# ScalarE makes the first graph's masks in a four-layer graph network; four loads or steps stand at other places

**Profile.** One profiled execution on the slowest core, in us unless ns is written; L12 is line 12 of the kernel. 1 busy time (PEld: TensorE's weight loads), 2 busy tenths in 40 slices (PEclk: granted clock), 3 DMA queues, 4 the chain that ended last, 5 costly groups with the idle time before them and its releaser, 6 DMA issues. The chain is left out here.

```text
span 3992.5 us, 99953 instructions
## 1 busy us (share of the span) xinstructions
PE 3864.2 (97%) x39008; PEld 3368.9 (84%) x39008; DVE 3062.9 (77%) x6268; ACT 2681.3 (67%) x5110; POOL 1823.4 (46%) x1365
## 2 busy tenths in 40 slices
PE   7999999999998999999999999997999999999998
PEld 5788888888886998889898989896888888888886
DVE  6788888888877776566666666665788888888888
ACT  5898998998996322233333333332999998998997
POOL 8648548548541111166666666665123123123121
PEclk9999999999998999999999999998999999999999
DMA  5324324323322112033333333333333333433320
GB/s 142 82 74 105 96 75 105 98 76 102 91 60 67 43 43 84 30 108 100 94 97 97 95 97 94 97 109 120 82 90 94 94 92 93 100 87 91 94 76 28
DMA packets 191972, 349.85 MB, mean 88 GB/s; under 512 B 29713, under 2 KB 133521, under 8 KB 191505
## 3 DMA queue, kind: packets, MB, share of 16 engines
q1 hardware_dynamic: 187856, 339.13, 30.3%
q10 hardware_dynamic: 3648, 4.33, 0.4%
HBM read 200.75 MB, written 41.94 MB: 61 GB/s over the span
## 5 line engine op out<-in xcount | busy, mean ns | idle before, releaser
L745 DVE CUSTOM_DVE_ANT_0 l_probs<-l_scores,l_penalty 128x1024 f32<-128x1024 f32 x1024 | 1238.5, 1218 | 59.8 <-PE l_turned L572 41.4
L928 ACT ACTIVATE l_probs<-l_probs,l_row_min 128x1024 f32<-128x1024 f32 x1024 | 1187.1, 1159 | 58.1 <-DVE l_row_min L745 41.1
L572 PE MATMUL l_turned<-shared_ident,l_probs 128*128 128x128 f32 x8192 | 1088.5, 275 | 15.1 <-DVE l_probs_t L721 7.9
L572 PEld LDWEIGHTS l_turned<-shared_ident,l_probs 128*128 128x128 f32 x8192 | 921.5, 141 | 183.1 <-issue 99.6
L721 ACT COPY l_probs_t<-l_turned 128x512 f32<-128x512 f32 x1536 | 848.7, 589 | 74.1 <-PE l_turned L572 72.3
L551 PE MATMUL l_scores<-l_k_stack,l_q_stack 96*128 96x512 f32 x2048 | 704.1, 431 | 28.8 <-DVE l_row_min L745 14.7
L1473 POOL TENSOR_SCALAR l_penalty<-shared_part_low 128x1024 f32<-128x1024 int32 x128 | 467.6, 3653 | 364.9 <-DVE l_row_min L1661 286.0
L591 PE MATMUL l_summed<-l_probs_t,l_values 128*32 128x128 f32 x16384 | 500.3, 274 | 1.5 <-ACT l_probs_t L721 1.5
L721 DVE COPY l_probs_t<-l_turned 128x512 f32<-128x512 f32 x512 | 352.2, 688 | 183.8 <-PE l_turned L572 180.4
L1612 ACT ACTIVATE l_probs<-l_probs,l_row_min 128x1024 f32<-128x1024 f32 x128 | 147.5, 1152 | 500.4 <-DVE l_row_min L1661 500.4
L122 POOL TENSOR_SCALAR l_moments<-l_moments 128x1 f32<-128x1 f32 x256 | 77.4, 302 | 885.1 <-DVE l_moments L117 884.5
(11 more groups left out here) (219 smaller groups left out, 7924.6 us busy)
## 6 DMA issues: line engine op xcount, KB each, us to landing
l_penalty<-adj SPq DMA_DIRECT2D x128, 512.0 KB, 3.7
shared_part_low<-adj SPq DMA_DIRECT2D x128, 512.0 KB, 3.8
l_k_stack<-shared_part_high SPq DMA_DIRECT2D x256, 128.0 KB, 2.4
l_q_stack<-shared_part_high SPq DMA_DIRECT2D x240, 128.0 KB, 2.4
l_k_stack<-shared_part_low SPq DMA_DIRECT2D x128, 128.0 KB, 2.4
shared_part_high<-after SPq DMA_DIRECT2D x16, 1024.0 KB, 7.0
after<-l_result SPq DMA_DIRECT2D x128, 128.0 KB, 3.7
l_q_stack<-shared_part_low SPq DMA_DIRECT2D x120, 128.0 KB, 2.4
```

The lines of the kernel that those rows point to most:

```text
L572: op = nc.tensor.transpose(turned[half % 2][:, j * P:(j + 1) * P], probs[:, item % RING, k * P:(k + 1) * P], ident[:])
L745: nc.vector.tensor_tensor_reduce(out=probs[:, item % RING, :], in0=scores[item % 2][:], in1=penalty[:, tile, :], scale=1.0, scalar=3.0e38, ...
L928: nc.scalar.activation(probs[:, item % RING, :], probs[:, item % RING, :], ACT.Exp, bias=row_min[:, head:head + 1], scale=-1.0, accum_out= ...
```

**Starting point.**

- median of 3 runs: 3996.89 us (3995.15 to 3997.66)
- the profiled execution: 3994.6 us, its span 3992.5 us
- mean granted TensorE clock: 0.988
- TensorE (PE) busy: 3864.2 us, 97%
- VectorE (DVE) busy: 3062.9 us, 77%
- ScalarE (ACT) busy: 2681.3 us, 67%
- GpSimd (POOL) busy: 1823.4 us, 46%

**Computes.**

```python
# layer 0 (adj is both the mask and the edge attribute), 8 heads of 32
nx = ln(x, ln1_g, ln1_b)
q, k, v = nx @ wq + bq, nx @ wk + bk, nx @ wv + bv
bias = where(adj > 0, 0.1 * adj * adj, -inf)
attn = softmax(q @ k.T / sqrt(32) + bias)
x1 = x + (attn @ v) @ wo + bo
x = x1 + gelu(ln(x1, ln2_g, ln2_b) @ w1 + b1) @ w2 + b2
# layers 1 and 2, one head of 256
w = softmax(where(adj == 0, -inf, (x @ Wq) @ (x @ Wk).T / 16))
x = ln(x + (w @ (x @ Wv)) @ Wo + bo, gamma, beta)
# layer 3, 8 heads of 32
attn = softmax(where(adj == 0, -inf, q @ k.T / sqrt(32)))
x = ln(x + (attn @ v) @ Wo + bo, gamma, beta)
```

**Change tried.**

- For the first graph (`g == 0`), GpSimd no longer makes the mask. ScalarE makes it with one activation per tile, `Relu(MASK - MASK * adj)`, in the place after its fourth exponential of a pass. It waits for GpSimd's scaled copy (`s_value`), and GpSimd waits for the mask (`s_first_mask`) before it takes the difference.
- The penalties of tile 0 are made in pass -8 and not -10, and wait until all eight tiles of the first input are normed.
- The identity is loaded after the second tile of x, not after the eighth.
- In the MLP the one-head weights are loaded in round 2 and not 6; the load of the first graph's input for the one-head layers stands in round 4 and not 6.
- In the one-head layers the load of layer 3's weights stands one step earlier (120, not 121), the four steps that split them stand one step later (124 to 127, not 123 to 126), and TensorE's product of the value bias with the output weights stands in the third of these (126, not 123).

```diff
--- before.py
+++ after.py
@@ -238,7 +238,7 @@
 def penalty_tile(unit):
 
     if unit < HALF:
-        if unit == FIRST_UNIT + 2:
+        if unit == FIRST_UNIT + HALF:
             return 0
         return unit + HALF if 0 < unit + HALF < TILES else None
     g, t = divmod(unit - TILES - 1, UNITS)
@@ -319,6 +319,8 @@
         s_out = [m.sem(f"out{i}") for i in range(OUT_RING)]
         if pre_norm:
             s_const, s_exponent = m.sem("const"), m.sem("exponent")
+            mask = m.sb("mask", [P, 1])
+            s_mask_filled, s_first_mask = m.sem("mask_filled"), m.sem("first_mask")
             s_columns, s_raw_first, s_raw_second, s_spreads = (m.sem("columns"), m.sem("raw_first"),
                                                                m.sem("raw_second"), m.sem("spreads"))
             s_gain_q, s_w_high, s_w_low = m.sem("gain_q"), m.sem("w_high"), m.sem("w_low")
@@ -454,7 +456,8 @@
                 if pre_norm:
                     for n in range(INPUT_RING):
                         load_x(n)
-                    sp.dma_start(ident[:], packed["ident"]).then_inc(s_const, 16)
+                        if n == 1:
+                            sp.dma_start(ident[:], packed["ident"]).then_inc(s_const, 16)
                 for t in range(TILES):
                     load_adj(0, t)
                 for p in passes:
@@ -488,17 +491,24 @@
                         if n:
 
                             pool.wait_ge(s_penalty, n)
+                        else:
+
+                            pool.wait_ge(s_normed, TILES)
                         nc.gpsimd.tensor_scalar(edge[:], adj, 0.1 ** 0.5, 0.0, ALU.mult, ALU.add).then_inc(s_value, 1)
                         pool.wait_ge(s_value, n + 1)
                         nc.gpsimd.tensor_tensor(edge[:], edge[:], edge[:], ALU.mult).then_inc(s_squared, 1)
                         pool.wait_ge(s_squared, n + 1)
-
-                        nc.gpsimd.tensor_scalar(penalty[:, t, :], adj, 1.0, 1.0, ALU.min,
-                                                ALU.subtract).then_inc(s_absent, 1)
-                        pool.wait_ge(s_absent, n + 1)
-                        nc.gpsimd.tensor_scalar(penalty[:, t, :], penalty[:, t, :], -MASK, 0.0, ALU.mult,
-                                                ALU.add).then_inc(s_mask, 1)
-                        pool.wait_ge(s_mask, n + 1)
+                        if g == 0:
+
+                            pool.wait_ge(s_first_mask, n + 1)
+                        else:
+
+                            nc.gpsimd.tensor_scalar(penalty[:, t, :], adj, 1.0, 1.0, ALU.min,
+                                                    ALU.subtract).then_inc(s_absent, 1)
+                            pool.wait_ge(s_absent, n - TILES + 1)
+                            nc.gpsimd.tensor_scalar(penalty[:, t, :], penalty[:, t, :], -MASK, 0.0, ALU.mult,
+                                                    ALU.add).then_inc(s_mask, 1)
+                            pool.wait_ge(s_mask, n - TILES + 1)
                         nc.gpsimd.tensor_tensor(penalty[:, t, :], penalty[:, t, :], edge[:],
                                                 ALU.subtract).then_inc(s_penalty, 1)
                     else:
@@ -510,6 +520,7 @@
                     inverse_deviation(nc, pool, moments[:, n % TILES, 1:2], exponent[:, 0:1], s_shifted, n, s_deviation)
 
                 if pre_norm:
+                    nc.gpsimd.memset(mask[:], MASK).then_inc(s_mask_filled, 1)
                     nc.gpsimd.memset(exponent[:], -0.5).then_inc(s_exponent, 1)
                     pool.wait_ge(s_exponent, 1)
                 for p in passes:
@@ -967,6 +978,16 @@
                                              bias=bias[:, group:group + 1]).then_inc(s_rounded, 1)
                     else:
                         nc.scalar.copy(to, source).then_inc(s_rounded, 1)
+
+                def make_mask(n):
+
+                    if n is None or not pre_norm or n >= TILES:
+                        return
+                    if n == 0:
+                        act.wait_ge(s_mask_filled, 1)
+                    act.wait_ge(s_value, n + 1)
+                    nc.scalar.activation(penalty[:, n, :], penalty[:, n, :].bitcast(I32), ACT.Relu,
+                                         bias=mask[:], scale=-MASK).then_inc(s_first_mask, 1)
 
                 if pre_norm:
                     nc.scalar.dma_start(weights.columns[:], column(packed["columns"]),
@@ -1003,6 +1024,7 @@
                     copy_half(act, nc.scalar.copy, half, s_copied_act)
                     exponential(item + 2)
                     round_side(second_work(p))
+                    make_mask(penalty_tile(p - 1))
                     if first_work(p) == first_queries:
                         move(act, first_queries)
 
@@ -1063,11 +1085,12 @@
                             sp.wait_ge(s_sum, (h - 1) * TILES + i + 1)
                             sp.dma_start(view(out_dram, h - 1)[:, i, :], x_sb[(h - 1) % 2][:, i, :]
                                          ).then_inc(s_out, 16)
-                    if h == BATCH - 2:
+                    if h == 2:
                         for layer, w in enumerate(single_packs):
                             sp.dma_start(single_raw[layer][:], matrices(w["matrices"])).then_inc(s_single, 16)
                             sp.dma_start(single.spreads[layer][:].rearrange("p v n -> p (v n)"),
                                          spread(w["spreads"])).then_inc(s_single, 16)
+                    if h == 4:
 
                         sp.wait_ge(s_w_low, DIM_TILES)
                         sp.dma_start(shared.place(shared.part_high, F32, DIM), view(out_dram, 0)
@@ -1367,8 +1390,8 @@
 
 
 
-            load_step = TILES * (ROUNDS - 1) + 1 if attend else None
-            make_steps = range(load_step + 2, load_step + 2 + len(coming_raw)) if attend else range(0)
+            load_step = TILES * (ROUNDS - 1) if attend else None
+            make_steps = range(load_step + 4, load_step + 4 + len(coming_raw)) if attend else range(0)
             side_banks = [side] if attend else [*scores, side]
 
             def parity(h):
@@ -1583,7 +1606,7 @@
                             weigh(step - 2)
                         for unit in units_of(step, 1):
                             side_product(*unit)
-                        if attend and step == make_steps[0]:
+                        if attend and step == make_steps[2]:
 
                             pe.wait_ge(s_spread_v, 1)
                             pe.wait_ge(s_side_free, UNITS * len(prepared))
```

**Estimate beforehand.** TensorE, 97% busy, was taken to bound the kernel, so only its starved stretches could give time. Start 3, first graph 9 less 2.5 for ScalarE, one-head layers 3.5, MLP nothing: 13 us gained, 3984 us, range 3977 to 3992.

**Outcome.** The edit saved 0.50% of the run time.

The kernel after takes 3976.07 us (median of 6 launches, 3973.07 to 3978.41) against 3996.02 us (6 launches, 3992.69 to 3998.03). The ratio is 0.9950 with a 95% interval of 0.9938 to 0.9963: faster by 20 us, where the interval spans 15 to 25. The range of the prediction ended at 3977, so it missed by 1 us, on the fast side, and the expected gain of 13 us was two thirds of the real one.

A forecast was written before the change was run, and what follows sets the result against it.

The forecast's parts named there:

- The MLP's loads were waited for by nobody: nothing.: MLP: moving the loads of the one-head weights and next layers' input gives no time, as nobody waited for them.
- TensorE's wait for the spread value bias: End of the one-head layers: TensorE's 3.4 us wait goes, the product standing two steps behind it; counted as 3.5 us.
- the clock in the first graph: Graph 0's stretch against graph 1's: TensorE clock 0.91 against 1.00, about 4 us lost, beside 5.8 us more idle time.
- The first graph, priced at 9 us of gain in the late units: First graph: without its two mask instructions GpSimd makes the next input's deviations in time; 9 us back.
- The masks' price of 2 to 3 us, spread over five units: First graph: ScalarE gets about 1.15 us more in each of five units, with about half a microsecond slack; 2 to 3 us lost.
- The start: Kernel start: earlier identity some 1.5 us, quieter layer norm 2 to 3, part lost to masks before the first exponential; 3 us kept.
- The way to a slower kernel that the prediction named: First graph: GpSimd holds ScalarE at masks in five units, 17 us, masks cost 6, deviations stay late; 4012 us; slower 0.05.

**Why the time fell by 20 us, and why the prediction said 13.**

The kernel became 20 us faster because TensorE no longer starves at three places. With both changes at the first graph alone it was 7.5 us faster (3995.88 to 3988.35 us), with the MLP's loads moved alone 5.0 us (3995.32 to 3990.31), with the end of the one-head layers changed alone 7.0 us (3995.32 to 3988.32); the sum is 19.5. Each part has an interval some 7 to 9 us wide, so that the sum comes this close to 20 is partly luck. The largest single cause within the first graph are ScalarE's masks (4.8 us alone), and the largest that the prediction missed is the MLP.

**"The MLP's loads were waited for by nobody: nothing." This step failed.** It was said of the loads of the one-head weights, moved from the MLP's round 6 to its round 2. The loads themselves had no reader near them, but the input of the last graph was issued behind their 3.8 MB on the same queue. It landed after 13.4 us where its kind takes 5.4. VectorE stood 5.91 us in front of it, and TensorE 3.91 us in front of VectorE. With the same loads issued behind that input, in the same microseconds, the wait was gone and the kernel 6.6 us faster. The prediction asked who reads the moved data, and not who stands behind it in the queue. At its new place in round 2 the same wait is 2.2 us long and its delay mostly caught up in the next round.

**TensorE's wait for the spread value bias, priced at 3.4 us: right mechanism, too small.** The product of the value bias waited 3.4 us for VectorE, and with the product two steps later the step was 5.9 us shorter (12.42 to 6.51 us between two row minima; 6.54 with this part alone); in two other traces with the wait in place the step took 13.6 and 13.7 us. The other 2.5 us are the clock and the product itself: in the 3.3 us behind the wait the granted clock was 0.55, the product took 1.78 us instead of 1.03, and the first score matmuls behind it were issued 0.43 us apart instead of 0.23. The MLP's wait shows the same: 3.91 us of standing still, and 5.5 us of the two rounds' length. There the granted clock was 0.50 in the 2.9 us behind the wait: of the two levels, 2.4 GHz and 1.2 GHz, TensorE ran mostly at the lower one for some 3 us behind each of these waits, where up to the wait it had run without a gap at 1.00. The prediction had counted the clock in the first graph, and left it out here.

**The first graph, priced at 9 us of gain in the late units: about right.** GpSimd was late with the deviations for the layer norm of the next graph since it needed 10.3 us per penalty tile; without its two mask instructions all three waits of VectorE (2.20, 2.99, 2.97 us) went, and the stretch with 545 matmuls fell from 54.9 to 44.3 us. But 54.9 was a long one: in the three other traces with this code the same stretch took 51.7, 51.8 and 52.3 us, at a granted clock of 0.93 and not 0.91. So the gain of these units is 7 to 11 us, by trace.

**The masks' price of 2 to 3 us, spread over five units: the size was near, the place wrong.** It is paid in the first two units, 3 to 4 us in the first eight items. ScalarE waits 3.7 us in front of the mask of tile 2 for GpSimd's scaled copy, and the first exponential stands behind it. The prediction had named this wait in its term for the start, but took only some 1 us off for it. In the later units ScalarE is busy 43.5 of 44.3 us; as TensorE is busy 42.6 us of them too, the masks can cost 1.7 us there at most.

**The start (the identity loaded earlier, and no penalty work of GpSimd beside the first layer norm), priced at 3 us: gained, and not kept when it stood alone.** These two edits alone gave 2.1 us at the first row minimum and nothing in the end (3996.24 against 3995.32 us), as GpSimd's chain still set the time of the later units. Beside the masks they gave 1.7 and 2.3 us at the first row minimum in two traces and 0.6 and 1.9 us at the 37th item, so how much of the 3 us the kernel after has stays open. That VectorE is free of GpSimd there is as it was read: an instruction of VectorE that began at 19.92 us took 1.98 us beside one of GpSimd's that began at 19.81 and took 1.94, and its like took 0.40 us with GpSimd idle. The Trainium skill, "SBUF — State Buffer", in its section "Terms", says that VectorE and GpSimd take turns on a shared pair of ports and that the loser is blocked for a full instruction; the two durations agree with it.

The first graph was therefore forecast at 9.5 us and gave 7.5 by launches (10 in the two traces, of which some is chance); the one-head layers 3.5 against 5.9 to 7.0; the MLP 0 against 5.0. What stays open is the finer split: the launches of one kernel lie 5 to 11 us apart from lowest to highest, so only the stretches of the traces separate the parts, and these too differ by some us where the code is the same. The way to a slower kernel that the prediction named, ScalarE held at each mask, occurred at one mask of eight.

**What to carry to other kernels.**

When a load moves, look at what is issued behind it on its queue and which in-order engine reads that: a bulk load for later goes behind the next input, not ahead of it. Price a wait of TensorE by the distance between two fixed instructions around it and not by the idle time alone; here a 3.4 us wait cost 5.9. And an earlier start can be worth nothing until the engine that sets the pace of the next stretch is faster too: here it gave 2.1 us at the first item and none at the end.

**What the runs showed of the hardware.**

- A ScalarE activation that reads int32 and writes float32 over 128x1024 took 1.15 us, as long as its exponential over float32 (1.14 us), where GpSimd took 3.62 us for the minimum and subtraction on the same int32 tile and 1.04 us for a multiplication and addition.
- The same code at full clock does not repeat to the microsecond. In layer 0 the seventh group of eight items of a graph took 20.67 us (from 318.83 us in the trace before) or 18.97 us (from 761.92 in the trace after), at a granted clock of 1.00 both times, and the short ones fall on other graphs in each trace. The second graph of layer 0 took 150.4 to 153.6 us in the four traces with the kernel before's code for that layer.
